# Maximum with zero on GpSimd, half of the loads from SyncE, and every fourth slot counted on ScalarE

**Trace summary.** The page is one execution under the profiler, slowest core; times in us unless marked ns, Lnnn a source line. Parts: engine busy times, 40 slices in busy tenths (PEclk is TensorE's granted clock), DMA queues, the critical chain, the costliest instruction groups (busy, mean ns, idle before and its releaser), DMA issues.

```text
span 1018.5 us, 9362 instructions
## 1 busy us (share of the span) xinstructions
PE 1003.3 (99%) x3439; PEld 465.4 (46%) x3439; DVE 930.3 (91%) x467; ACT 926.8 (91%) x451; POOL 807.7 (79%) x1076
## 2 busy tenths in 40 slices
PE   8999999999999999999999999999999999999996
PEld 5543444444444444444444444444444444444785
DVE  0899999999999989999998999999899998989994
ACT  6789999989898998989999898998989899899994
POOL 6497989888998978888887897888798798879401
PEclk9999999999999999999999999999999999999998
DMA  9988998889799888979888897988889898898701
GB/s 314 348 291 270 312 310 276 303 279 315 255 319 306 284 280 288 316 243 315 292 285 281 281 313 252 318 290 277 296 268 310 277 296 282 284 315 264 255 6 33
DMA packets 167728, 282.59 MB, mean 277 GB/s; under 512 B 83072, under 2 KB 100096, under 8 KB 167680
## 3 DMA queue, kind: packets, MB, share of 16 engines
q0 software_dynamic: 147456, 269.03, 79.2%
q1 hardware_dynamic: 19648, 12.73, 4.1%
q10 hardware_dynamic: 576, 0.20, 0.1%
HBM read 277.17 MB, written 4.19 MB: 276 GB/s over the span
## 4 chain that ended last, share of the span: by engine, by line
PE 89%; ACT 4%; DVE 3%; issue 3%; DMA 1%; SPq 0%; POOL 0%; POOLq 0%; DVEq 0%
PE acc L594 77%; PE work L579 6%; ACT t_tiles L448 2%; ACT junk L436 1%; DVE a_tiles L340 1%; PE work L566 1%; PE acc L544 1%; ACT a_tiles L427 1%; DVE t_tiles L349 1%; DMA g_sb<-in_x 1%; PE acc L618 1%; PE work L618 1%; PE acc L633 1%; PE work L557 1%; PE acc L604 0%
## 5 line engine op out<-in xcount | busy, mean ns | idle before, releaser
L724 POOL DMA_DIRECT2D a_tiles<-in_adj x1024 | 748.3, 739 | 156.6 <-PE work L579 91.8
L594 PE MATMUL acc<-t_tiles,g_sb 128*128 128x512 f32 x1920 | 842.1, 596 | 2.8 <-ACT t_tiles L448 2.8
L349 DVE STREAM_TRANSPOSE t_tiles<-a_tiles 128x4096 f32<-128x4096 f32 x128 | 568.1, 4438 | 31.1 <-ACT a_tiles L427 30.2
L594 PEld LDWEIGHTS acc<-t_tiles,g_sb 128*128 128x128 f32 x1920 | 360.3, 190 | 460.9 <-issue 455.6
L448 ACT ACTIVATE t_tiles<-t_tiles 128x4096 f32<-128x4096 f32 x128 | 461.8, 3608 | 60.5 <-DVE t_tiles L349 60.5
L427 ACT ACTIVATE a_tiles<-a_tiles 128x4096 f32<-128x4096 f32 x105 | 378.6, 3605 | 0.0
L342 DVE TENSOR_SCALAR a_tiles<-a_tiles 128x4096 f32<-128x4096 f32 x105 | 237.2, 2259 | 1.5 <-DMA a_tiles<-in_adj 1.5
L340 DVE SCALAR_TENSOR_TENSOR a_tiles<-a_tiles 128x4096 f32<-128x4096 f32 x23 | 100.9, 4385 | 27.8 <-DMA a_tiles<-in_adj 27.8
L579 PE MATMUL work<-a_tiles,fold_bf 128*32 128x512 bf16 x960 | 65.4, 391 | 1.3 <-issue 1.3
L702 POOL TENSOR_TENSOR o_sb<-y_sb,mean 128x512 f32<-128x512 f32 x15 | 27.1, 1804 | 37.3 <-DVE var_eps L334 37.0
L579 PEld LDWEIGHTS work<-a_tiles,fold_bf 128*32 128x32 bf16 x960 | 19.8, 94 | 53.0 <-issue 37.8
(11 more groups left out here) (65 smaller groups left out, 180.8 us busy)
## 6 DMA issues: line engine op xcount, KB each, us to landing
a_tiles<-in_adj POOLq DMA_DIRECT2D x1024, 256.0 KB, 4.8
x_sb<-in_x SPq DMA_DIRECT2D x16, 256.0 KB, 2.8
out_dram<-o_sb SPq DMA_DIRECT2D x15, 256.0 KB, 3.4
g_sb<-in_x SPq DMA_DIRECT2D x3, 1024.0 KB, 10.5
g_sb<-in_x SPq DMA_DIRECT2D x4, 256.0 KB, 4.3
out_dram<-o_sb SPq DMA_DIRECT2D x2, 128.0 KB, 2.7
eye_sb<-in_eye ACTq DMA_DIRECT2D x1, 64.0 KB, 3.3
junk<-in_L_gnn_W_proj ACTq DMA_DIRECT2D x1, 64.0 KB, 3.7
```

Source lines behind the costliest of these rows:

```text
L349: V.transpose(t_tiles[:, k % T_RING, :].rearrange("p (b i r) -> p i b r", i=STRIPS, r=32), a_chunk(k).rearrange("p i (b r) -> p i b r", r= ...
L594: ins = T.matmul(acc[:, g % 2, :], g_sb[:, c, b, :], t_tiles[:, k % T_RING, b * GROUP:(b + 1) * GROUP], start=(c == 0 and b == 0), stop=(c ...
L724: pool.dma_start(a_tiles[32 * q + j:32 * q + 32:4, n % A_RING, :, :], strips[j::4, :, at:at + RUN]).then_inc(a_loaded[n % A_RING], 16)
```

**Starting point.**

| what | value |
|---|---|
| time, median of 3 | 1018.93 us |
| profiled execution: time, span | 1020.3 us, 1018.5 us |
| TensorE busy, granted clock | 1003.3 us (99%), 0.995 |
| VectorE busy | 930.3 us (91%) |
| ScalarE busy | 926.8 us (91%) |
| GpSimd busy (issue of loads included) | 807.7 us (79%) |
| fold matmuls (L579) | 65.4 us in 960 |
| VectorE cut alone (L342) | 105 of 2259 ns |
| VectorE cut and square (L340) | 23 of 4385 ns |
| HBM traffic | 276 GB/s over the span |

**Computes.**

```python
sim = tanh(adj * adj); filt = sim * (adj > 0)
new_adj = filt with only its top 350 of each row kept
h2 = tanh(x @ W_proj + b_proj)
feat = relu(new_adj @ (h2 @ W_gcn) + b_gcn)
out = layernorm(x + feat)
```

**Change tried.** Odd chunks outside the last group are cut by GpSimd and squared by ScalarE; even ones are cut and squared at once by VectorE. (In the last group, only which engine cuts the chunks that ScalarE squares changes.) GpSimd issues 8 of the 16 loads of a slot, SyncE the other 8, after the first three slots. The fourth slot of each group but the last is not folded on TensorE; ScalarE takes the sign of its two chunks, in place and after they are transposed, with the sum of each row. Chunk 1 is squared by ScalarE at the place where its tanh stood. The bound at the end has a third term. Semaphores and waits follow.

```diff
+SYNC_ROWS = 2
-ON_VECTOR = 8
-HEAD = 3
+    BY_FOLD = WIDES - 1
+    FOLDED = (GROUPS - 1) * BY_FOLD
...
+        def by_fold(n):
+            return n % WIDES < BY_FOLD
+        def fold_index(n):
+            return n // WIDES * BY_FOLD + n % WIDES
+        def wait_slot(engine, n):
+            done = n - A_RING + 1
+            if done <= COUNTS and by_fold(done - 1):
+                engine.wait_ge(folded, fold_index(done - 1) + 1)
+            elif done <= COUNTS:
+                engine.wait_ge(s_counted, 2 * ((done - 1) // WIDES + 1))
+            else:
+                engine.wait_ge(a_counted, 4 * (done - COUNTS))
+            engine.wait_ge(turned, 2 * done)
...
-        on_vector = [k % ON_VECTOR == 0 or k < HEAD or LAST <= k < ALL - 1 and k % 4 != 3 for k in range(ALL)]
+        on_vector = [k % 2 == 0 if k < LAST else k < ALL - 1 and k % 4 != 3 for k in range(ALL)]
...
         def _(sp):
+            for n in range(A_RING, ALL_WIDE):
+                wait_slot(sp, n)
+                for dst, src in slot_pieces(n, range(4 - SYNC_ROWS, 4)):
+                    sp.dma_start(dst, src).then_inc(a_half_loaded[n % A_RING], 16)
+                g, w = divmod(n, WIDES)
+                if w == WIDES // 2 and g >= 1:
+                    rows_in_and_out(g - 1)
...
         def _(dve):
-                square(k)
-                if k < HEAD - 1:
+                if on_vector[k]:
+                    square(k)
+                if k == 0:
+                    turn(0)
...
-                elif k >= HEAD:
-                    turn(k - 1)
+                elif k >= LAST:
+                    turn(k - 1)
+                elif k % 2 == 0:
+                    turn(k - 1)
+                    turn(k)
...
         def _(act):
+            def count_turned(k):
+                g, part = k // CHUNKS, k % 2
+                act.wait_ge(turned, k + 1)
+                S.activation(a_chunk(k), a_chunk(k), ACT.Sign, accum_out=s_count[:, 2 * g + part:2 * g + part + 1])\
+                    .then_inc(s_counted, 1)
...
-            filter(1)
+            square(1)
             for m in range(G_EARLY, X_STEPS):
                 copy_g(m)
...
+                elif k % 2 == 1 and k >= 3:
+                    if not by_fold((k - 2) // 2):
+                        count_turned(k - 2)
+                    filter(k - 2)
                     square(k)
-                if k >= HEAD:
                     filter(k - 1)
-                if k % 2 == 1 and 3 <= k <= LAST + 1:
-                    count_folded((k - 3) // 2)
+                    if not by_fold(k // 2):
+                        count_turned(k - 1)
+                if k % 2 == 1 and 3 <= k <= LAST + 1 and by_fold((k - 3) // 2):
+                    count_folded(fold_index((k - 3) // 2))
...
         def _(pe):
-                if k % 2 == 1 and 1 < k < LAST:
+                if k % 2 == 1 and 1 < k < LAST and by_fold(k // 2):
                     fold_slot(k // 2)
...
         def _(pool):
+            def cut(k):
+                a = a_chunk(k)
+                wait_landed(pool, k // 2)
+                wait_squared(pool, k - 1)
+                G.tensor_scalar(a, a, 0.0, None, ALU.max).then_inc(cut_ready, 1)
+
+            for n in range(ALL_WIDE):
                 if n == 0:
                     pool.wait_ge(x_first_loaded[3], 16)
+                elif n == A_RING:
+                    cut(1)
+                if n >= A_RING:
+                    if not on_vector[2 * n - 3]:
+                        cut(2 * n - 3)
+                    wait_slot(pool, n)
+                for dst, src in slot_pieces(n, range(4) if n < A_RING else range(4 - SYNC_ROWS)):
+                    pool.dma_start(dst, src).then_inc(a_loaded[n % A_RING], 16)
```

More of the change, by code:

```diff
@@ L85, in build @@
         a_count = sb("a_count", [D, CHUNKS, 2])
[L86 to L89, removed]
+        f_count = sb("f_count", [D, FOLDED])
+        s_count = sb("s_count", [D, 2 * (GROUPS - 1)])
+        bound = sb("bound", [D, 2 + 2 * (GROUPS - 1)])
+        bound_max = sb("bound_max", [D, 3])
+        bound_all = sb("bound_all", [1, 3])
         over_i = sb("over_i", [1, 1], I32)
@@ L125, in build @@
         half_set = sem("half_set")
+        a_half_loaded = [sem(f"a_half_loaded{s}") for s in range(A_RING)]
         a_loaded = [sem(f"a_loaded{s}") for s in range(A_RING)]
@@ L135, in build @@
         folded = sem("folded")
+        s_counted = sem("s_counted")
         f_counted = sem("f_counted")
@@ L172, in build, with wait_landed, slot_pieces @@
         e_f = t_tiles[:, 0:2, :].rearrange("p s n -> p (s n)")[:, 0:N]
+        def by_fold(n):
[11 more added lines that the diff above has]
+            engine.wait_ge(turned, 2 * done)
+        def wait_landed(engine, n):
+            later = n // A_RING
+            engine.wait_ge(a_loaded[n % A_RING], 256 + 64 * (4 - SYNC_ROWS) * later)
+            if later:
+                engine.wait_ge(a_half_loaded[n % A_RING], 64 * SYNC_ROWS * later)
+        def slot_pieces(n, rows):
+            g, w = divmod(n, WIDES)
+            strips = adj[(GROUPS - 1 - g) * GROUP:(GROUPS - g) * GROUP, :].rearrange("(i c) n -> c i n", c=32)
+            return [(a_tiles[32 * q + j:32 * q + 32:4, n % A_RING, :, :],
+                     strips[j::4, :, w * WIDE + q * RUN:w * WIDE + (q + 1) * RUN]) for j in rows for q in (0, 2, 1, 3)]
         def a_chunk(k):
@@ L271, in _, with rows_in_and_out @@
             sp.wait_ge(pre_ready, X_STEPS)
[L272 to L276, removed]
+            def rows_in_and_out(g):
                 if g >= 1:
@@ L284, in _ @@
                         .then_inc(o_stored, 16)
+            for n in range(A_RING, ALL_WIDE):
+                wait_slot(sp, n)
+                for dst, src in slot_pieces(n, range(4 - SYNC_ROWS, 4)):
+                    sp.dma_start(dst, src).then_inc(a_half_loaded[n % A_RING], 16)
+                g, w = divmod(n, WIDES)
+                if w == WIDES // 2 and g >= 1:
+                    rows_in_and_out(g - 1)
+            sp.wait_ge(used, T_RING + ALL - 3)
+            for dst, src in ((same_row_sb, same_row), (same_fold_sb, same_fold)):
+                sp.dma_start(dst, src).then_inc(same_loaded, 16)
+            rows_in_and_out(GROUPS - 1)
             for half in range(2):
@@ L337, in square @@
                 a = a_chunk(k)
[L338 to L342, removed]
+                wait_landed(dve, k // 2)
+                V.scalar_tensor_tensor(a, a, 0.0, a, ALU.max, ALU.mult).then_inc(squared_v, 1)
             def turn(k):
@@ L355, in _ @@
                 g, c = divmod(k, CHUNKS)
-                square(k)
-                if k < HEAD - 1:
-                    turn(k)
-                    if k == 0:
-                        dve.wait_ge(consts_loaded, 32)
-                        V.tensor_copy(fold_bf[:, :], fold_sb[:, :]).then_inc(fold_ready, 1)
-                elif k >= HEAD:
-                    turn(k - 1)
+                if on_vector[k]:
+                    square(k)
+                if k == 0:
+                    turn(0)
+                    dve.wait_ge(consts_loaded, 32)
+                    V.tensor_copy(fold_bf[:, :], fold_sb[:, :]).then_inc(fold_ready, 1)
+                elif k >= LAST:
+                    turn(k - 1)
+                elif k % 2 == 0:
+                    turn(k - 1)
+                    turn(k)
                 if c == FINISH_AT and 1 <= g < GROUPS - 1:
@@ L391, in _ @@
             dve.wait_ge(mv_ready, GROUPS - 1)
-            dve.wait_ge(bound_mm, 2)
+            dve.wait_ge(bound_mm, 3)
             V.tensor_reduce(bound[:, 0:2], work[:, 4, 0:CHUNKS * 2].rearrange("p (c t) -> p t c", t=2),
                             AX.X, ALU.add).then_inc(bound_step, 1)
-            V.tensor_reduce(bound[:, 2:], work[:, 4, D:D + COUNTS].rearrange("p (g c) -> p g c", c=WIDES),
+            V.tensor_reduce(bound[:, 2:GROUPS + 1], work[:, 4, D:D + FOLDED].rearrange("p (g c) -> p g c", c=BY_FOLD),
                             AX.X, ALU.add).then_inc(bound_step, 1)
-            dve.wait_ge(bound_step, 2)
-            V.tensor_reduce(bound_max[:, :], bound[:, :], AX.X, ALU.max).then_inc(bound_step, 1)
-            add_half(0)
[L400 to L403, removed]
+            V.tensor_reduce(bound[:, GROUPS + 1:], work[:, 4, 2 * D:2 * D + 2 * (GROUPS - 1)]
+                            .rearrange("p (g c) -> p g c", c=2), AX.X, ALU.add).then_inc(bound_step, 1)
+            dve.wait_ge(bound_step, 3)
+            for t, cols in enumerate((slice(0, 2), slice(2, GROUPS + 1), slice(GROUPS + 1, 2 * GROUPS))):
+                V.tensor_reduce(bound_max[:, t:t + 1], bound[:, cols], AX.X, ALU.max).then_inc(bound_step, 1)
+            add_half(0)
+            dve.wait_ge(bound_turned, 3)
+            V.tensor_reduce(bound_all[:, :], work[0:1, 0, 0:3 * D].rearrange("p (t d) -> p t d", t=3), AX.X, ALU.max)\
+                .then_inc(bound_step, 1)
+            dve.wait_ge(bound_step, 7)
```

(51 more changed lines are left out.)

**Estimate beforehand.** The prediction took TensorE, busy for 99% of the span, to bound the kernel: 1018.9 less 15.3 for folds, plus 4.2 at the start and 0.3 at the end, gives 1008.1 us, range 1003 to 1020.

**Outcome.** Run time went up by 20.8%.

The changed kernel took 1231.38 us (median of 4 runs, 1230.26 to 1233.19) against 1018.83 us: 1.208 times the time before, 95% interval 1.2065 to 1.2101. Forecast were 1008.1 us and faster. The profiled execution has a span of 1230.4 us at a mean granted clock of 0.925.

The account below looks back on a forecast made before the run.

Parts of the forecast that it names:

- the loads land early enough: Loads of adj, half issued by GpSimd at 0.739 us each: claimed to arrive in time, with no term in the sum.
- the maximum on GpSimd: GpSimd's new maximum of 4096 elements per slot: about 5 us expected, at most 8.3; GpSimd's work 11 to 12 us a slot.
- The rival that the prediction named: GpSimd's maximum takes 8.3 us, so GpSimd needs 15.2 us a slot and sets the pace: about 1027 us; slower given 0.21.
- 15 folds less: TensorE's path: every fourth fold of a slot goes, 15 of 60 at 1.02 us each, saving 15.3 us.
- 4.2 us lost at the start: Start: ScalarE does chunk 1's tanh behind the last copies of g, so TensorE begins that chunk about 4.2 us later.
- 0.3 at the end: End of the kernel: the longer bound adds about 0.3 us.
- The counted slots on ScalarE: Every fourth slot, two Sign passes at 3.8 us: 18.5 us on ScalarE, absorbed by four buffers and shorter other slots.

**Why the prediction was wrong.**

**The main cause.** Half of the loads of a slot (two chunks of adj, 4.19 MB) went to SyncE, and there they come too slowly to feed TensorE. With this split as the only change to the kernel before, it took 1220.7 us against 1019.6; with the split and the maximum taken out of the changed kernel, it took 1010.5 us, and with only the maximum taken out 1248.6. At TensorE's pace a slot has to come within 14.8 us, 283 GB/s. GpSimd's loads do that: 343 to 348 GB/s at a full busy share of the DMA engines. In the changed kernel 8 us at 275 GB/s take turns with 10 us at 200, and slots follow each other at 18.7 us, so VectorE waits 306.6 us for loads and TensorE pauses.

**What makes those loads slow.** Two things were seen. SyncE's loads of 8 partitions keep the DMA engines busy for only about half of their time: a stretch that was nearly theirs alone had a busy share of 0.53 and 198 GB/s. The Trainium skill, page "DMA: Bandwidth & Descriptors", section "Why a DMA increments its semaphore by 16 and not by 1", says that a load is split over the largest number of engines, up to 16, that divides the slowest dimension of its source and of its destination, that a load of SyncE takes the lowest-numbered of them, and one of GpSimd takes the next ones in turn; 8 of 16 agrees with the 0.53 here. And the full rate came only where the loads under way at one time land in both the lower and the upper 64 partitions: with the maximum left out, all loads on GpSimd in their old pieces, and only their order changed so that one half is filled after the other, the kernel took 1442.0 us instead of 1010.5, at 197 GB/s over the span instead of 279 and at a full busy share. The rate rose there twice a slot, as often as the half changes, and not four times, as often as the columns of adj do that are read. The same limit shows with pieces of 16 partitions, of which each lies in one half and which filled the busy share: 228 GB/s from SyncE, 232 from GpSimd. The Trainium skill, page "SBUF — State Buffer", section "Door 1: The DMA port swizzle", gives 64 partitions half of the ports and a rate that approaches about 218 GB/s; the 197 to 232 GB/s here lie on both sides of it. Another section of that page of the Trainium skill, "Can I just issue two DMAs to hit both halves?", says that loads to the two halves at once do not help; here, with loads of 8 partitions from GpSimd, they do, 279 against 197 GB/s over the span, and the measurement decides. SyncE's loads would fill one half at a time too if they follow one another on the same engines, which the trace does not show. No run separated whether its 198 GB/s are set by the engines or by the half. The busy share speaks for the engines: 198 GB/s at 0.53 would be 374 at a full share (an estimate from these two numbers), where the half-by-half order has 202 (212 at 1.05).

**The step that failed first: "the loads land early enough."** The prediction counted what a load costs its issuer, and took for granted, without a term for it, that it is served as before; this split alone cost 201 us (1220.7 against 1019.6). No row of the kernel before showed SyncE bringing adj, and the kernel's odd order of pieces (quarters 0, 2, 1, 3 of the 128 partitions) was not asked what it is for.

**The second step that failed: the maximum on GpSimd.** About 5 us were expected and at most 8.3, by the rate of a two-input multiply of 512 elements (1.04 us), and so 11 to 12 us of work a slot. It took 10.5 us for 4096 elements, 2.57 ns each against 2.03 for the multiply, so the bound was none. The Trainium skill, page "GPSIMD Engine Reference", section 4.1, calls one-input operations roughly line-rate; this one is not, VectorE did the same maximum in 2.26 us, and the measurement decides. In the measured kernel this was not the limit, since leaving the maximum out gave 1248.6 us, not less than 1231.4. But it would have been the next. With it, 8 issues of 0.6 us and about 1 us of the layer norm, GpSimd needs about 16 us a slot (an estimate from their measured lengths), more than TensorE's 14.8. And with the split alone undone, so that GpSimd had the maximum and all 16 issues, the kernel took 1368.1 us with GpSimd 96% busy. The rival that the prediction named, GpSimd setting the pace at about 1027 us, had the right engine for that case and was too mild (by its own terms, 0.1 us in each of 61 slots and 4.2 at the start, it comes to about 1029), and was not what happened in the measured one.

**What held.** The rest of the sum: 15 folds less (15.3 us), 4.2 us lost at the start, 0.3 at the end, 1008.1 us. The kernel with the split and the maximum taken out took 1010.5 us; its folds were busy 49.1 us instead of 65.4, and TensorE's wait at the start was 4.19 us. That this equals the forecast 4.2 is in part luck, as the figures that it was worked out from (59.4 less 55.02) give 4.4. The 0.3 us at the end was not measured by itself. The counted slots on ScalarE cost TensorE nothing there: it was busy for 879 of the 880 us from 70 to 950.

**What stays open.** Why the changed kernel is 17 us slower still without the maximum was not settled. Nor was the maximum tried with fast loads and half of the issues elsewhere, so its price in that setting is an estimate only.

**What to carry to other kernels.**

A load has two prices, the issuer's time and the rate at which it is served. Moving loads to an idle queue saves the first and can lose the second, so work out the GB/s that the pace needs and look for a row of that queue with that shape. If a kernel's loads have an odd order or stride, find out which part of memory is filled at the same time before cutting the stream in two. And do not price an operation on GpSimd from a short one of another kind: time the very operation at the very size.

**What the runs showed of the hardware that was not expected.**

- The order of 16 otherwise equal loads set the rate: 343 GB/s at full busy share when they alternate between the lower and upper 64 partitions, 199 to 226 (stretches of 20 us from 480 to 560 us) when they fill one half after the other.
- A busy share of the DMA engines near 1 is no sign of full rate: 1.02 stood beside 343 GB/s and 1.05 beside 199.
- A small operation of VectorE took much longer beside GpSimd's maximum. The cast of 128 x 32 elements, 0.14 us in the kernel before, took 9.32 us when it began during one, and ended with it:

```profile
37.49 10.57 POOL L784 TENSOR_SCALAR a_tiles<-a_tiles 128x4096 f32<-128x4096 f32 x1
...
38.78 9.32 DVE L401 CAST fold_bf<-fold_sb 128x32 bf16<-128x32 f32 x1
```

- GpSimd's issue of a load took 739 ns on average while VectorE did the maxima, also with the split as the only change, and 598 to 607 ns in kernels with the same pieces in which VectorE did none of them in that form. What makes it longer was not tested.
